# Tokens of an audio tower numbered clip-major: the layout of the transfers and of the state columns

## The diff under test

The two tokens of a clip in one tile stand on neighbouring partitions: token 2c on partition 2c and its successor on 2c+1, instead of c and c+64. So a transfer of `xt`, `pos` or `out` has the clip as its outermost dimension (64 rows, 32 KB of x each, or 2 KB of positions or results) where it had the time step outermost (2 rows) or was cut in two transfers. A group of block rows is now 16 clips with two blocks each, where it was 32 clips with one block. The state of the first and second time step lies in the even and odd columns, read and written with a step of two. The loads of the last, half-filled tile go to even partitions, with 9 transfers instead of 11 for its block rows; a constant column masks the odd ones in the routing.

```diff
-    token = (p[:, None, None] % CLIPS) * NBLK + 2 * t + p[:, None, None] // CLIPS
+    token = (p[:, None, None] // 2) * NBLK + 2 * t + p[:, None, None] % 2
...
             def load_token_rows(tile):
                 t, p, n = tile
                 done(sp, "maxed8", tile, 2)
-                sp.dma_start(xt[p][:], x[:, bass.ds(2 * t * BLOCK, 2 * BLOCK), :].rearrange("b (tl r) d -> tl b (r d)", tl=2)).then_inc(xt_in[p], 16)
+                sp.dma_start(xt[p][:], x[:, bass.ds(2 * t * BLOCK, 2 * BLOCK), :].rearrange("b r d -> b (r d)")).then_inc(xt_in[p], 16)
...
-                    sp.dma_start(xt[0][:, cols], x[:, 0:2 * BLOCK, :].rearrange("b (tl r) d -> tl b (r d)", tl=2)[:, :, cols]
+                    sp.dma_start(xt[0][:, cols], x[:, 0:2 * BLOCK, :].rearrange("b (tl r) d -> b tl (r d)", tl=2)[:, :, cols]
                                  ).then_inc(first_in[part] if part < Q - 1 else xt_in[0], 16)
...
                 for s in range(ST):
-                    tl, bh = s // 2, s % 2
-                    src = x[bh * BL:(bh + 1) * BL, bass.ds((2 * t + tl) * BLOCK, BLOCK), :]
+                    src = x[s * BL // 2:(s + 1) * BL // 2, bass.ds(2 * t * BLOCK, 2 * BLOCK), :]
                     sp.dma_start(xx[p][:, 0, s * JR * D:(s + 1) * JR * D],
-                                 src.rearrange("b (q j) d -> b q (j d)", q=Q)).then_inc(xx_in[p], 16)
+                                 src.rearrange("b (q j) d -> b q (j d)", j=JR)).then_inc(xx_in[p], 16)
...
             def load_pos(tile):
                 t, p, n = tile
                 done(sp, "posb", tile, 2)
-                for tl in range(2):
-                    sp.dma_start(pos[p][tl * CLIPS:(tl + 1) * CLIPS, :],
-                                 a["L0_tok_pos_emb"][bass.ds(2 * t + tl, 1), :].broadcast_to([CLIPS, D])).then_inc(pos_in[p], 16)
-
-            def store(tile, steps=2):
+                both = a["L0_tok_pos_emb"][bass.ds(2 * t, 2), :].rearrange("(a t) d -> a (t d)", a=1)
+                sp.dma_start(pos[p][:], both.broadcast_to([CLIPS, 2 * D])).then_inc(pos_in[p], 16)
+
+            def store(tile):
                 t, p, n = tile
                 done(sp, "h3ed", tile)
-                for tl in range(steps):
-                    sp.dma_start(out[:, bass.ds(2 * t + tl, 1), :].rearrange("b t d -> b (t d)"),
-                                 h3[p][tl * CLIPS:(tl + 1) * CLIPS, :]).then_inc(stored[p], 16)
+                sp.dma_start(out[:, bass.ds(2 * t, 2), :].rearrange("b t d -> b (t d)"), h3[p][:]).then_inc(stored[p], 16)
...
-                pool.tensor_tensor(carried[:], state[1 - tile[1]][:, :, CLIPS:P], decay[:], ALU.mult).then_inc(S["carriedd"], 1)
+                pool.tensor_tensor(carried[:], state[1 - tile[1]][:, :, 1:P:2], decay[:], ALU.mult).then_inc(S["carriedd"], 1)
...
-                pool.tensor_tensor(decayed[:], state[tile[1]][:, :, 0:CLIPS], decay[:], ALU.mult).then_inc(S["decayedd"], 1)
+                pool.tensor_tensor(decayed[:], state[tile[1]][:, :, 0:P:2], decay[:], ALU.mult).then_inc(S["decayedd"], 1)
...
-                dve.tensor_tensor(now[:, :, 0:CLIPS], carried[:], u_now[:, :, 0:CLIPS], ALU.add).then_inc(S["stated0"], 1)
+                dve.tensor_tensor(now[:, :, 0:P:2], carried[:], u_now[:, :, 0:P:2], ALU.add).then_inc(S["stated0"], 1)
...
-                dve.tensor_tensor(now[:, :, CLIPS:P], decayed[:], u_now[:, :, CLIPS:P], ALU.add).then_inc(S["stated1"], 1)
+                dve.tensor_tensor(now[:, :, 1:P:2], decayed[:], u_now[:, :, 1:P:2], ALU.add).then_inc(S["stated1"], 1)
```

More of the change, by code:

```diff
@@ L55 @@
 C_SEL = C_LT4 + G * G
-C_END = C_SEL + PAIRS
+C_EVEN = C_SEL + PAIRS
+C_END = C_EVEN + 1
 MATS = [(6, D), (2, CH), (2, CH), (2, CH), (NC, D), (2, E + D), (2, D), (2, D), (NC,), (NC,)]
@@ L82, in constants @@
     c[:, C_SEL:C_SEL + PAIRS] = p[:, None] % PAIRS == np.arange(PAIRS)[None, :]
+    c[:, C_EVEN] = p % 2 == 0
     return c
@@ L272, in block_ready @@
             if is_tile(tile, TILES - 1):
-                eng.wait_ge(last_xx_in, 16 * 11)
+                eng.wait_ge(last_xx_in, 16 * 9)
             else:
@@ L326, in load_last_token_rows @@
                 done(sp, "maxed8", tile, 2)
-                sp.dma_start(xt[p][0:CLIPS, 0:valid], x[:, start:ROWS, :].rearrange("b r d -> b (r d)")).then_inc(last_xt_in, 16)
-                sp.dma_start(xt[p][0:CLIPS, valid:], zeros[:, valid:]).then_inc(last_xt_in, 16)
-                sp.dma_start(xt[p][CLIPS:P, :], zeros[:, :]).then_inc(last_xt_in, 16)
+                sp.dma_start(xt[p][0:P:2, 0:valid], x[:, start:ROWS, :].rearrange("b r d -> b (r d)")).then_inc(last_xt_in, 16)
+                sp.dma_start(xt[p][0:P:2, valid:], zeros[:, valid:]).then_inc(last_xt_in, 16)
+                sp.dma_start(xt[p][1:P:2, :], zeros[:, :]).then_inc(last_xt_in, 16)
             def load_last_block_rows(tile):
@@ L337, in load_last_block_rows @@
                 done(sp, "summed", tile, 2)
[L338 to L347, removed]
+                by_group = lambda rows_of: x[:, rows_of, :].rearrange("(s c) j d -> c s (j d)", s=ST)
+                cols = xx[p][:, 0, :].rearrange("p (s n) -> p s n", s=ST)
+                for q in range(Q - 1):
+                    sp.dma_start(cols[q:P:2 * Q, :, :], by_group(slice(start + q * JR, start + (q + 1) * JR))).then_inc(last_xx_in, 16)
+                sp.dma_start(cols[Q - 1:P:2 * Q, :, 0:left], by_group(slice(start + full, ROWS))).then_inc(last_xx_in, 16)
+                sp.dma_start(cols[Q - 1:P:2 * Q, :, left:], zeros[0:P // (2 * Q), 0:ST * (JR * D - left)]).then_inc(last_xx_in, 16)
+                for q in range(Q, 2 * Q):
+                    sp.dma_start(cols[q:P:2 * Q, :, :], zeros[0:P // (2 * Q), :]).then_inc(last_xx_in, 16)
             def load_pos(tile):
@@ L351, in load_pos, with store_last @@
                 done(sp, "posb", tile, 2)
-                for tl in range(2):
-                    sp.dma_start(pos[p][tl * CLIPS:(tl + 1) * CLIPS, :],
-                                 a["L0_tok_pos_emb"][bass.ds(2 * t + tl, 1), :].broadcast_to([CLIPS, D])).then_inc(pos_in[p], 16)
-            def store(tile, steps=2):
+                both = a["L0_tok_pos_emb"][bass.ds(2 * t, 2), :].rearrange("(a t) d -> a (t d)", a=1)
+                sp.dma_start(pos[p][:], both.broadcast_to([CLIPS, 2 * D])).then_inc(pos_in[p], 16)
+            def store(tile):
                 t, p, n = tile
                 done(sp, "h3ed", tile)
-                for tl in range(steps):
-                    sp.dma_start(out[:, bass.ds(2 * t + tl, 1), :].rearrange("b t d -> b (t d)"),
-                                 h3[p][tl * CLIPS:(tl + 1) * CLIPS, :]).then_inc(stored[p], 16)
+                sp.dma_start(out[:, bass.ds(2 * t, 2), :].rearrange("b t d -> b (t d)"), h3[p][:]).then_inc(stored[p], 16)
+            def store_last(tile):
+                t, p, n = tile
+                done(sp, "h3ed", tile)
+                sp.dma_start(out[:, 2 * t:NBLK, :].rearrange("b t d -> b (t d)"), h3[p][0:P:2, :]).then_inc(stored[p], 16)
             def place_weights(tile):
@@ L372, in window_of_loads @@
                 if at(6):
-                    store(at(6), 1 if is_tile(at(6), TILES - 1) else 2)
+                    store_last(at(6)) if is_tile(at(6), TILES - 1) else store(at(6))
                 if at(0):
@@ L409, in _ @@
                     for p in range(2):
-                        sp.wait_ge(stored[p], 32 * 2)
+                        sp.wait_ge(stored[p], 16 * 2)
                     sp.dma_start(first8[:], out[0, 0:E, :]).then_inc(first8_in, 16)
@@ L420, in _ @@
                 window_of_loads(window(k), k)
-            sp.wait_ge(stored[0], 32 * (TILES // 2))
-            sp.wait_ge(stored[1], 32 * (TILES // 2) - 16)
+            for p in range(2):
+                sp.wait_ge(stored[p], 16 * (TILES // 2))
             sp.wait_ge(final_dve, 1)
@@ L461, in add_pos @@
                     pool.wait_ge(stats_in, 32)
-                pool.wait_ge(pos_in[p], 32 * (n + 1))
+                pool.wait_ge(pos_in[p], 16 * (n + 1))
                 done(pool, "h1ed", tile, 1)
@@ L641, in evacuate_z @@
                 act.activation(zT[:].rearrange("p c n -> p (c n)"), bank[7][:, 0:D], ACT.Copy).then_inc(S["zTevac"], 1)
-                act.activation(z_first[:, :, bass.ds(2 * t, 2)], bank[7][:, 0:D].rearrange("p (c n) -> p c n", c=2)[:, :, 0:P:CLIPS],
+                act.activation(z_first[:, :, bass.ds(2 * t, 2)], bank[7][:, 0:D].rearrange("p (c n) -> p c n", c=2)[:, :, 0:2],
                                ACT.Copy).then_inc(S["zfirst"], 1)
@@ L1118, in result @@
                 if not (isinstance(n, int) and n < 1):
-                    dve.wait_ge(stored[p], 32 * n)
+                    dve.wait_ge(stored[p], 16 * n)
                 dve.tensor_tensor(h3[p][:], bank[7][:, 0:D], h2[p][:], ALU.add).then_inc(S["h3ed"], 1)
@@ L1304, in _ @@
             periods(dve, period, between)
-            link(dve.memset(chosen[CLIPS:P, 2 * TILES - 2:2 * TILES, :], 0.0))
```

(2 more changed lines are left out.)

## The computation

```python
# tokenizer: one token from each block of 16 rows
w = softmax(blocks @ w_proj_w + w_proj_b)            # over the 16 rows
wmean = sum(w * blocks); wvar = sum(w * (blocks - wmean)**2); bmax = blocks.max(rows)
h = layernorm([wmean, sqrt(wvar), bmax] @ s_proj_w + s_proj_b) + pos_emb[block]
# attention with a decaying state, one step for each token of a clip
attn = softmax(sum(q * k) * scale)                   # over heads
state = decay * state + (1 - decay) * attn * v
h = h + layernorm((q * state + sigmoid(q * aug)) @ Wo + bo)
# feed-forward: shared experts, and routed experts (their rows land in the first tokens)
h = h + ffn(layernorm(h))
```

## Where the time went without the edit

| | |
|---|---|
| median of 3 runs | 1462.21 us (1459.61 to 1464.24) |
| profiled execution, its own time | 1462.6 us |
| span of the profile | 1460.8 us |
| busy: PE, PEld, DVE, ACT, POOL | 570.7, 321.2, 519.2, 352.2, 280.7 us |
| mean granted TensorE clock | 0.725 of full speed |
| HBM read, written | 112.84 MB, 3.09 MB: 79 GB/s over the span |
| chain that ended last | DMA 57% (xt from x: 53%), SyncE's queue 13%, DVE 12%, PE 8% |

### One profiled run, no edit

One profiled execution on the slowest core, in us unless ns is written; L12 is line 12 of the kernel. 1 busy time (PEld: TensorE's weight loads), 2 busy tenths in 40 slices (PEclk: granted clock), 3 DMA queues, 4 the chain that ended last, 5 costly groups with the idle time before them and its releaser, 6 DMA issues.

```text
span 1460.8 us, 10106 instructions
## 1 busy us (share of the span) xinstructions
PE 570.7 (39%) x2530; PEld 321.2 (22%) x2530; DVE 519.2 (36%) x1609; ACT 352.2 (24%) x712; POOL 280.7 (19%) x474
## 2 busy tenths in 40 slices
PE   0005323532514505315235054153250450538958
PEld 0002112211312303113123032131130220315524
DVE  1112412531523504415225145053251350547664
ACT  0103203312303303113123032131230320316422
POOL 0001211311211202112112022021120220215412
PEclk9998656756757757667577576675775765769989
DMA  2621332222231231322322312312223123135100
GB/s 73 207 91 70 99 99 75 77 85 81 68 92 64 79 99 45 90 79 65 90 74 71 99 59 78 98 48 88 78 67 96 60 80 97 49 104 165 41 9 1
DMA packets 40551, 116.49 MB, mean 80 GB/s; under 512 B 17412, under 2 KB 24020, under 8 KB 36948
## 3 DMA queue, kind: packets, MB, share of 16 engines
q1 hardware_dynamic: 40532, 116.27, 25.4%
HBM read 112.84 MB, written 3.09 MB: 79 GB/s over the span
## 4 chain that ended last, share of the span: by engine, by line
DMA 57%; SPq 13%; DVE 12%; PE 8%; another core or an unknown queue 4%; issue 4%; ACT 1%; POOL 1%; DVEq 0%; ACTq 0%; POOLq 0%
DMA xt<-in_x 53%; DVE product L989 6%; SPq L318 5%; DMA xx<-in_x 3%; SPq L368 3%; PE psum L788 3%; PE psum L824 2%; SPq L360 2%; SPq L309 1%; DVE bn L1025 1%; SPq L353 1%; PE psum L924 1%; SPq L390 1%; DMA xt<-in_zeros 1%
## 5 line engine op out<-in xcount | busy, mean ns | idle before, releaser
L989 DVE CUSTOM_DVE_ANT_0 product<-xt,psum,wproj_b 128x256 f32<-128x256 f32 x384 | 161.8, 477 | 855.5 <-DMA xt<-in_x 850.3
L788 PE MATMUL psum<-mats,aT 128*128 128x512 f32 x288 | 174.7, 740 | 671.9 <-DVE state L1083 671.1
L788 PEld LDWEIGHTS psum<-mats,aT 128*128 128x128 f32 x288 | 60.9, 227 | 747.0 <-issue 422.6
L604 ACT ACTIVATE psum<-rows 128x256 f32<-128x256 f32 x24 | 9.3, 387 | 690.5 <-DVE half_tanh L1108 690.5
L447 POOL TENSOR_TENSOR carried<-state,decay 128x256 f32<-128x256 f32 x24 | 17.4, 727 | 709.9 <-DVE state L1083 709.9
L748 PE MATMUL psum<-xx,spread 128*32 128x512 f32 x768 | 93.5, 630 | 152.1 <-POOL spread L453 152.1
L564 ACT ACTIVATE xx<-xx 128x4096 f32<-128x4096 f32 x24 | 86.9, 3619 | 129.8 <-DMA xx<-in_x 129.7
L771 PE MATMUL psum<-mats,stats 128*128 128x256 f32 x288 | 74.7, 414 | 5.7 <-ACT stats L589 5.1
L748 PEld LDWEIGHTS psum<-xx,spread 128*32 128x32 f32 x768 | 23.4, 115 | 218.0 <-POOL spread L453 154.0
L771 PEld LDWEIGHTS psum<-mats,stats 128*128 128x128 f32 x288 | 57.8, 206 | 21.0 <-ACT stats L589 12.5
L824 PE MATMUL psum<-mats,late 128*128 128x256 f32 x192 | 57.8, 455 | 0.0
(11 more groups left out here) (157 smaller groups left out, 1012.7 us busy)
## 6 DMA issues: line engine op xcount, KB each, us to landing
xx<-in_x SPq DMA_DIRECT2D x92, 512.0 KB, 14.0
xt<-in_x SPq DMA_DIRECT2D x22, 2048.0 KB
pos<-in_L_tok_pos_emb SPq DMA_DIRECT2D x48, 64.0 KB, 10.5
tower_out<-h SPq DMA_DIRECT2D x47, 64.0 KB, 2.0
mats<-in_mats SPq DMA_DIRECT2D x1, 2828.0 KB, 58.9
xt<-in_x SPq DMA_DIRECT2D x4, 512.0 KB
xt<-in_experts SPq DMA_DIRECT2D x1, 2048.0 KB, 11.2
weight<-expo SPq DMA_DIRECT2D x96, 2.0 KB, 10.7
```

What stands on the lines that cost most here:

```text
L788: last = pe.matmul(to, aT[:, c, :], w[:, c, :], start=(c == 0), stop=(c == 1))
L989: last = dve.tensor_tensor_reduce(out=product[:, j, :], in0=xt[p][:, c * D:(c + 1) * D], in1=wproj_p[:, 0:D], scale=1.0, scalar=wproj_b[:, ...
```

## Timing with the edit

The kernel now needs 56.5% less time.

| | before | after |
|---|---|---|
| median | 1461.76 us (4 runs) | 635.5 us (4 runs, 632.35 to 637.31) |
| ratio, 95% interval | | 0.4345 (0.4324 to 0.4366) |
| span of the profile | 1460.8 us | 630.5 us |
| VectorE busy; waiting for xt | 519.2; 850.3 us | 518.8; 11.2 us |
| TensorE matmuls busy; mean granted clock | 570.7 us; 0.725 | 518.5 us; 0.965 |

The kernel takes less than half of its time before. The span fell by 830.3 us, and VectorE's wait for the token rows alone by 850.3 - 11.2 = 839.1 us; VectorE's work is what it was, to half a microsecond.

What follows compares the result with a forecast made beforehand. The token-row load was taken to bound the kernel: periods falling from 58.3 to 24.5 us save 33.8 us for each of 22 loads, 744 us, so 1462 - 744 = 718 us; forecast 720 us, 8 in 10 between 655 and 810 us.

Steps and rivals of the forecast that it cites:

- What bounds the kernel: Mid-kernel period of 58.3 us: the token-row load takes 46.2 us, and VectorE waits 37.8 us for it in each.
- Why the load is slow: Token-row load: two outermost rows occupy only two of 16 DMA engines, 45 GB/s; with 64 rows all share it.
- The price of the new load: Token-row load after the change: 11.2 us for 2 MB at 187 GB/s, as the experts' weights landed before.
- The ceiling built on that price: DMA transfers for each tile: about 4.2 MB at 187 GB/s take 22.4 us, with 1 to 2 us of collision added.
- the loop of the load: Landed load through products, h3 and store to next landing: 12.1 plus 11.2 gives 23.3 us, with collision 24.5 us.
- VectorE's own work: VectorE in each period: 20.5 us of work almost without a gap, just below the new period of 24.5 us.
- the rest of the loop: From a landed token load through products and h3 to the store and the next load's issue: 12.1 us.
- The strongest way to no gain: Block-row loads, now 16 outermost rows, fall to few engines; 2 MB again take 46 us each period: about 1465 us.
- The strided state columns: State of the two time steps in even and odd columns: should cost next to nothing.

## Review

### Why the prediction had the direction right and the time too high

The main cause of the outcome: the load of token rows, 2 MB for each tile, had two outermost rows and so kept only 2 of the 16 DMA engines busy; it took 46.2 us of each period of 58.3 us. With the clip outermost it has 64 rows, 13 of its packets run at a time where there were 2, it lands in 8.1 us, and VectorE's wait for it fell from 850.3 to 11.2 us of the span. With that one line put back to two outermost rows and all else changed, the kernel took 1430.7 us; with the kernel before changed in the token loads only, to 64 outermost rows, it took 710.5 us.

Point by point:

- **What bounds the kernel.** The prediction said: the token load, which VectorE waits for in every period. That held: the wait fell by 839 us and the span by 830 us.
- **Why the load is slow.** The prediction said: two outermost rows keep two of 16 DMA engines. The DMA share bears it out: 0.14 in a stretch of nearly nothing but the token load with two rows, 0.26 with four. Of its 16 KB packets 2.0 and 4.0 run at a time there. The Trainium skill, "DMA: Bandwidth & Descriptors", section "Rules for kernel authors", says that an outermost dimension of fewer than 16 confines a transfer to at most that many engines. The trace agrees, with these shares.
- **The price of the new load: the step that failed.** The prediction's sum for the new period put 11.2 us for it, the landing time of the experts' weights in the kernel before, as many bytes into the same tile. It measured 8.1 us. The 11.2 us weren't a price of 2 MB alone: they include what was in flight beside them. The traffic of the kernel before from 1323 to 1336 us, the experts' load in it, shows this:

```profile
DMA packets 891, 4.20 MB, mean 323 GB/s; under 512 B 219, under 2 KB 348, under 8 KB 634
...
xx<-in_zeros SPq DMA_DIRECT2D x1, 1024.0 KB, 7.0
```

  In these 13 us 4.20 MB moved, at 323 GB/s, where the prediction had read 187 GB/s from 2 MB in 11.2 us. The experts' 16 KB packets (1323.5 to 1336 us) were as quick as those of the new token load, 0.61 and 0.62 us in the median, but on average 6.3 of them ran at a time against 13.0; the engines had other loads to move as well.
- **The ceiling built on that price.** From 187 GB/s the prediction worked out 22.4 us of transfers for each tile, and added 1 to 2 us to the period for token rows and block rows in each other's way. Neither shows: a stretch with a token load moved 302 GB/s, over 100 us, about five periods, the DMA engines are busy for 71% at 211 GB/s, and the period is shorter than the 22.4 us.
- **What sets the period then.** The prediction had the loop of the load at 24.5 us, with VectorE's own work of 20.5 us in each period just below it. With the load at 8.1 us (and 11.6 us for the rest of the loop, forecast at 12.1) the loop is 19.7 us, VectorE's work is the longest, and the period is 20.55 us. The difference of 24.5 - 20.55 = 3.95 us in 22 periods is 87 us, about the miss of 84.5 us: 720 us forecast, 635.5 us measured. With VectorE's maxima cut by 59.6 us the time fell by 15.6 us, so VectorE did set the period, and the next limit is close behind.
- **The strongest way to no gain**, that the block rows with 16 outermost rows instead of 32 fall to few engines, didn't come: they land in 9.1 us, before in 14.0 us.
- **A part that the prediction left out.** Beyond the number of outermost rows, the renumbering is worth 75 us, since it lets one transfer reach all 128 partitions. With the load cut into two transfers of 64 partitions each, the kernel after took 711.0 us; cut into two of 128 partitions each, 633.9 us. With halves of the partitions the load takes 12.4 us and the period 24.2 us (nine of them from 213.98 to 431.81 us), close to the forecast period, for a reason that the forecast didn't have. The Trainium skill, "SBUF — State Buffer", section "Door 1: The DMA port swizzle", says that partitions 0 to 63 reach only half of the ports by which transfers enter the memory. The runs agree: 206 GB/s into halves with the engines 99% busy, 321 GB/s into all partitions.
- **The strided state columns** cost next to nothing, as said: the two operations on VectorE and GpSimd for the odd and decayed state took 422 and 737 ns in the median, and 417 and 726 ns before.

### What to carry to other kernels

Count the outermost rows of each large transfer, and see which partitions it reaches at a time: here two, four and eight rows kept two, four and eight of the 16 DMA engines busy, and transfers into half of the partitions ran at two thirds of the rate though the engines were busy for 95 to 99% of the time. Price a transfer by the rate at which all transfers together moved bytes in a stretch, not by the landing time of one that shared the engines. When the sum of a loop comes near an engine's own work, take the longer of the two, and look for which price would swap them.

### What the hardware showed that was not expected

- Four outermost rows were hardly better than two, and eight took more than half of the time of two: 46.2, 43.4 and 26.4 us for the same 2 MB (1430.7, 1299.6 and 1001.6 us for the kernel), though twice as many DMA engines were busy with four. One 16 KB packet took 0.61 us with two rows, 1.21 with four and 1.25 with eight. The map of the Trainium skill, "SBUF — State Buffer", section "Door 1: The DMA port swizzle", has partitions 32 apart within the same half (0 to 63, or 64 to 127) on one port; by it, four engines that walk in step through 32 partitions each would use two ports, and eight through 16 each would use four. The times fit that, but with four and eight rows no run here changed the ports and kept the engines, and the engines there also read neighbouring blocks of the same clips, so for these two it is argued and not shown.
- A queue with a transfer on two engines held back the issue of others: four loads of block rows took 22.8 us to issue before, at 634 us, and 2.8 us after; with the token load alone put back to two rows they took 21.4 us again. In the middle of the kernel this cost nothing by itself: the chain of waits from 220 to 1300 us doesn't pass through these issues, as the token load in front lasted longer. At the start it did cost: of the first 220 us of that chain some 160 are issues on SyncE's queue, mostly of block rows and weights; single loads of block rows at 91.73, 96.58 and 131.07 us took 4.8, 4.9 and 13.9 us to issue there.
